# A decoder layer on eight cores: the order of splits, expert products and PSUM banks at the end of its second attention

## What was changed

The splits of experts 6 and 7 that stood among the steps of the eighth unit (`SPLIT_AT`, `SPLIT_LO_AT` of units 6 and 7) move behind it, to the points "end0", "end1", "tail1", "tail2" and "tail3". The last three weighted values no longer follow on one another: a quarter of expert 4's product goes into the last step, a quarter and the turn of the seventh unit stand between the first two, the other half between the second and the third, and expert 5 behind the third, ahead of the last turn. The fills `("G", 0)` and `("I", 0)` get banks 2 and 3 to themselves, so the others' turns in the two banks are counted without them. Expert 15 is finished in three parts (columns 0-1, 2, 3 of four) rather than in two halves, each with its own store. On VectorE the second half of wp's split stands behind the first maxima of the second attention, and the splits of experts 11 to 15 alternate with the multiplications of experts 8 to 12.

```diff
@@ -111,10 +111,11 @@
     for _k, _unit in enumerate(_units):
         for _part in range(_parts):
             FILL_AT.setdefault(POINTS[_i + _k * _parts + _part], []).append((_unit, _part, _parts))
-FILL_AT["tail0"] = [(("E", 4), 0, KD)]
-FILL_AT["tail1"] = [(("E", 4), _part, KD) for _part in range(1, KD)]
+FILL_AT[7, 5] = [(("E", 4), 0, KD)]
+FILL_AT["end0"] = [(("E", 4), 1, KD)]
+FILL_AT["end1"] = [(("E", 4), 2, KD), (("E", 4), 3, KD)]
 for _point, _units in (
-        ("tail2", [("X", 1)]), ("tail3", [("E", 5), ("E", 6)]), ("tail4", [("T", 1), ("E", 7)]),
+        ("end2", [("E", 5)]), ("tail2", [("X", 1)]), ("tail3", [("E", 6)]), ("tail4", [("T", 1), ("E", 7)]),
         ("tail5", [("R", 1)]), ("tail6", [("I", 1)])):
     FILL_AT[_point] = [(unit, 0, 1) for unit in _units]
 
@@ -122,28 +123,32 @@
 for _point, _units in FILL_AT.items():
     for _unit, _part, _parts in _units:
         if _part == _parts - 1:
-            _at = (POINTS + ["tail1"])[POINTS.index(_point) + 1] if _point in POINTS else _point
+            _at = POINTS[POINTS.index(_point) + 1] if _point in POINTS else _point
             EVACUATE_AT.setdefault(_at, []).append(_unit)
 FILL = [unit for units in FILL_AT.values() for unit, part, _ in units if part == 0]
 FILL_NO = {unit: i for i, unit in enumerate(FILL)}
 TURNED = [u for u in FILL if u[0] in "KVT"]
 LATER = [u for u in FILL if u[0] != "E"]
+OWN_BANK = {("G", 0): 2, ("I", 0): 3}
+RING = [u for u in FILL if u not in OWN_BANK]
 
 SPLIT_AT, SPLIT_LO_AT = {}, {}
 
 ON_POOL = {i for i, (piece, _) in enumerate(CHUNKS) if PIECES[piece][0].startswith("ctx")}
 for _unit, _piece in ((e, PIECE["expert", e]) for e in range(1, NH)):
 
-    _hi = {4: (2, 3, 4, 5), 5: (1, 4, 5, 5)}.get(_unit, (1, 2, 3, 5))
-    _lo = {4: ((4, 4), (4, 5), (5, 4), (5, 4)), 5: ((5, 4), (6, 4), (6, 5), (6, 5)), 6: ((7, 0), (7, 3), (7, 4), (7, 5)),
-           7: ("tail1", "tail1", "tail2", "tail2")}.get(_unit, ((_unit, 2), (_unit, 4), (_unit, 4), (_unit + 1, 1)))
+    _hi = {4: (2, 3, 4, 5), 5: (1, 4, 5, 5), 7: ("end0", "end0", "end1", "end1")}.get(_unit, (1, 2, 3, 5))
+    _lo = {4: ((4, 4), (4, 5), (5, 4), (5, 4)), 5: ((5, 4), (6, 4), (6, 5), (6, 5)), 6: ((7, 0), "tail1", "tail1", "tail1"),
+           7: ("tail2", "tail3", "tail3", "tail3")}.get(_unit, ((_unit, 2), (_unit, 4), (_unit, 4), (_unit + 1, 1)))
     for _c, _point, _chunk in zip(_hi, _lo, chunks_of(_piece)):
-        SPLIT_AT.setdefault((_unit, _c), []).append(_chunk)
+        SPLIT_AT.setdefault(_c if _unit == 7 else (_unit, _c), []).append(_chunk)
         SPLIT_LO_AT.setdefault(_point, []).append(_chunk)
 HALF_BANKS = (2, 3, 4, 7, 6, 5, 2, 3)
 FULL = list(range(NH, E))
 EBANKS = (0, 6, 4, 2)
-GATE_GROUPS = ((7, 0, range(0, 5)), (6, 0, range(5, 10)), (5, 0, range(10, 15)), (FILL_NO["R", 1] % 2, 0, range(15, E)))
+LAST_PARTS = ((0, 2), (2, 3), (3, 4))
+LAST_BANKS = (2, 2, 3, 0)
+GATE_GROUPS = ((7, 0, range(0, 5)), (6, 0, range(5, 10)), (5, 0, range(10, 15)), (RING.index(("R", 1)) % 2, 0, range(15, E)))
 
 
 def decoder_layer(nc, x_in, ctx_in, qkv_w, out_w, xqkv_w, xproj_w, router_w, expert_w, qk_bias, row_bias, decay,
@@ -438,7 +443,12 @@
             return slice(b * T, b * T + T)
 
         def fill_bank(unit):
-            return FILL_NO[unit] % 2
+            return OWN_BANK[unit] if unit in OWN_BANK else RING.index(unit) % 2
+
+        def fill_bank_free(eng, unit):
+
+            if unit not in OWN_BANK and RING.index(unit) >= 2:
+                filled(eng, RING[RING.index(unit) - 2])
 
         def score_bank(m, f2):
 
@@ -538,11 +548,10 @@
             while nxt[0] < len(PIECES):
                 load_next()
 
-            for half in range(2):
-                sp.wait_ge(e_add, add_no(E - 1) + 1 + half)
-                ks = slice(half * KD // 2, (half + 1) * KD // 2)
-                sp.dma_start(y_out[:, ks, :], acc[:, ks, :]).then_inc(y_st, 16)
-            sp.wait_ge(y_st, 32)
+            for part, (first, last) in enumerate(LAST_PARTS):
+                sp.wait_ge(e_add, add_no(E - 1) + 1 + part)
+                sp.dma_start(y_out[:, first:last, :], acc[:, first:last, :]).then_inc(y_st, 16)
+            sp.wait_ge(y_st, 16 * len(LAST_PARTS))
 
 
         @block.gpsimd
@@ -867,9 +876,14 @@
                     normalised(ln3, 0)
                 if (u, c) == after(ROUTE_AT, 2):
                     gate_exp(0)
+            for chunk in SPLIT_AT["end0"]:
+                split(chunk)
             attended_again_hi(NU - 2)
+            evacuate("end1")
+            for chunk in SPLIT_AT["end1"]:
+                split(chunk)
             attended_again_hi(NU - 1)
-            evacuate("tail1")
+            evacuate("end2")
             inverse_std(ln3, 1)
             normalised(ln3, 1)
             evacuate("tail3")
@@ -1125,7 +1139,6 @@
                                          in1=qx_hi[:, f, :], op0=ALU.mult, op1=ALU.subtract).then_inc(q_lo, 1)
             split_half("wp", 0, 0)
             evacuate("F10")
-            split_half("wp", 0, 1)
 
             def maximum(h):
                 dve.wait_ge(max_mm, h + 1)
@@ -1202,6 +1215,7 @@
                 maximum(j)
                 evacuate(f"M{j}")
             evacuate("M4")
+            split_half("wp", 0, 1)
             for n in range(NSTEP):
                 u, c = n // NC, n % NC
                 r, m = n % PR, CS[c]
@@ -1233,8 +1247,9 @@
             attended_again_lo(NU - 1)
             split_low_parts("tail1")
             evacuate("tail2")
+            split_low_parts("tail2")
             scale_shift(ln3, 1)
-            split_low_parts("tail2")
+            split_low_parts("tail3")
             evacuate("tail4")
             evacuate("tail5")
             largest_logits(1)
@@ -1253,30 +1268,28 @@
                     split_piece("expert", NH + e // 2)
                 dve.wait_ge(half_mm, e + 1)
                 multiply(add_no(e, 1), e, blocks(HALF_BANKS[e], width=T), tokens(1)).then_inc(half_mul, 1)
-            for e in range(NH + 3, NH + 6):
-                split_piece("expert", e)
             for e in FULL:
-                if e + 6 < E:
-                    split_piece("expert", e + 6)
+                if e + 3 < E:
+                    split_piece("expert", e + 3)
                 bk = EBANKS[(e - NH) % 4]
                 if e < E - 1:
                     dve.wait_ge(e_mm, e - NH + 1)
                     src = psum[:, bk:bk + 2, 0:2 * NTK].rearrange("p k (f t) -> p k f t", f=2)
                     multiply(add_no(e), e, src, slice(0, NTK)).then_inc(e_mul, 1)
 
-            for half in range(2):
-                dve.wait_ge(e_mm, len(FULL) + half)
+            for part, (first, last) in enumerate(LAST_PARTS):
+                dve.wait_ge(e_mm, len(FULL) + part)
                 for b in range(LB):
                     gates_spread(b, E - 1)
-                g = gateB[:, E - 1, :].unsqueeze(1).to_broadcast([P, 2, NTK])
-                ks = slice(2 * half, 2 * half + 2)
+                g = gateB[:, E - 1, :].unsqueeze(1).to_broadcast([P, last - first, NTK])
+                ks = slice(first, last)
                 i = add_no(E - 1)
                 need(dve, e_add, i - 1)
                 t = tmp[i % 2][:, ks, :]
-                src = psum[:, EBANKS[(len(FULL) - 1) % 4] + half, 0:2 * NTK].rearrange("p (f t) -> p f t", f=2)
-                dve.tensor_tensor(t, src, g, ALU.mult).then_inc(e_mul, 1)
-
-                dve.wait_ge(e_mul, len(FULL) + half)
+                src = psum[:, LAST_BANKS[first], 0:(last - first) * NTK]
+                dve.tensor_tensor(t, src.rearrange("p (f t) -> p f t", f=last - first), g, ALU.mult).then_inc(e_mul, 1)
+
+                dve.wait_ge(e_mul, len(FULL) + part)
                 dve.wait_ge(e_add, i)
                 dve.tensor_tensor(acc[:, ks, :], acc[:, ks, :], t, ALU.add).then_inc(e_add, 1)
 
@@ -1372,7 +1385,7 @@
                         lambda kd: (wop_hi[:, kd, :], wop_lo[:, kd, :]),
                         arriving("wo") if b == 0 else None).then_inc(out_mm, 1)
 
-            def expert(e, dst, cols, half_done=None, part=0, parts=1):
+            def expert(e, dst, cols, parts_done=None, part=0, parts=1):
                 hi, lo = ew[e % ESLOTS]
                 mm = None
                 for nb in range(KD):
@@ -1381,16 +1394,15 @@
                     n = slice(nb * P, nb * P + P)
                     mm = product(dst(nb), lambda kd: (hi[:, kd, n], lo[:, kd, n]),
                                  lambda kd: (nT_hi[:, kd, cols], nT_lo[:, kd, cols]))
-                    if half_done is not None and nb == KD // 2 - 1:
-                        mm.then_inc(half_done, 1)
+                    if parts_done is not None and nb + 1 in [last for _, last in LAST_PARTS[:-1]]:
+                        mm.then_inc(parts_done, 1)
                 return mm
 
             def fill(point):
                 for unit, part, parts in FILL_AT.get(point, []):
-                    i, bk, kind = FILL_NO[unit], fill_bank(unit), unit[0]
-
```

(29 more changed lines are left out.)

## What the kernel has to compute

```python
x = x + self_attention(layernorm(x), qkv_w, qkv_b, out_w, out_b, decay_alpha)  # (16, 100, 512), 16 heads of 32
x = x + cross_attention(layernorm(x), ctx_1024, W_qkv, W_proj, b_proj)         # ctx (16, 722, 512), 16 heads
x = x + mixture(layernorm(x), router_w, router_b, expert_w)

def mixture(tokens, router_w, router_b, expert_w):     # 16 experts of 512 x 512, 6 of them per token
    probs = softmax(tokens @ router_w.T + router_b)
    top_p, top_i = top_k(probs, 6)
    top_p = top_p / (sum(top_p) + 1e-10)
    gate = zeros(T, 16).at[arange(T)[:, None], top_i].add(top_p)
    acc = maximum(sum(gate), 1e-10)
    for e in range(16):
        out = out + x @ expert_w[e] * gate[:, e:e + 1]
    return out / acc[:, None] + 1e-10 * sum(top_p)
```

## Where the time went without the edit

| what | value |
| --- | --- |
| measured time, median of 3 (lowest) | 242.87 us (242.33) |
| span of the profiled execution, slowest core (all cores 234.6 to 240.7) | 240.7 us |
| TensorE matmul busy | 220.5 us, 92% |
| VectorE busy | 173.5 us, 72% |
| ScalarE busy | 152.9 us, 64% |
| GpSimd busy | 139.0 us, 58% |
| chain that ended last: TensorE, VectorE, ScalarE, DMA, GpSimd | 58%, 12%, 10%, 9%, 4% |
| idle before the router's products, 182.9 to 184.4 us | 1.51 us |

### Profiler output for the unedited kernel

One profiled execution on the slowest core, in us unless ns is written; L12 is line 12 of the kernel. 1 busy time (PEld: TensorE's weight loads), 2 busy tenths in 40 slices (PEclk: granted clock), 3 DMA queues, 4 the chain that ended last, 5 costly groups with the idle time before them and its releaser, 6 DMA issues.

```text
span 240.7 us, 6560 instructions; the slowest of 8 cores (234.6 to 240.7 us)
## 1 busy us (share of the span) xinstructions
PE 220.5 (92%) x2625; PEld 169.6 (70%) x2625; DVE 173.5 (72%) x315; ACT 152.9 (64%) x375; POOL 139.0 (58%) x135
## 2 busy tenths in 40 slices
PE   7399896999999979999999988988997999999993
PEld 3288444564577646766666656887787999999993
DVE  1758797388746457487897877899383989899443
ACT  2759699998484416788998988889132496333000
POOL 5079934425037005567886867669499745504992
PEclk9979999999999999999999999999799999999999
DMA  6999794406933991478496940001798044550001
GB/s 176 310 270 323 263 313 138 146 31 225 208 53 81 136 205 48 72 197 136 171 231 104 354 162 3 3 3 41 187 338 276 3 172 147 217 174 3 0 3 68
DMA packets 11802, 36.03 MB, mean 150 GB/s; under 512 B 4018, under 2 KB 7858, under 8 KB 8826
## 3 DMA queue, kind: packets, MB, share of 16 engines
q1 hardware_dynamic: 11772, 35.62, 52.9%
HBM read 30.14 MB, written 0.42 MB: 127 GB/s over the span
## 4 chain that ended last, share of the span: by engine, by line
PE 58%; DVE 12%; ACT 10%; DMA 9%; POOL 4%; issue 4%; SPq 1%; ACTq 0%; DVEq 0%; POOLq 0%
PE psum L1294 46%; DMA raw<-xqkv_w 5%; DMA raw<-qkv_w 4%; POOL P_lo L618 3%; DVE negm L1133 3%; PE psum L1495 3%; ACT probs L745 2%; PE psum L1553 2%; ACT wx_hi L665 2%; PE psum L1521 2%; ACT P L856 1%; DVE ew_lo L902 1%; ACT P_hi L854 1%; DVE wqkv_lo L902 1%; POOL att L612 1%
## 5 line engine op out<-in xcount | busy, mean ns | idle before, releaser
L618 POOL TENSOR_TENSOR P_lo<-P,P_hi 128x400 f16<-128x400 f32 (+1 forms) x48 | 50.9, 1070 | 33.6 <-ACT P L856 33.5
L1294 PE MATMUL psum<-nT_hi,ew_lo 128*128 128x100 f16 (+1 forms) x384 | 68.2, 224 | 0.0
L1294 PE MATMUL psum<-nT_lo,ew_hi 128*128 128x100 f16 (+1 forms) x384 | 68.2, 224 | 0.0
L1294 PE MATMUL psum<-nT_hi,ew_hi 128*128 128x100 f16 (+1 forms) x384 | 68.1, 224 | 0.0
L902 DVE SCALAR_TENSOR_TENSOR ew_lo<-raw,ew_hi 128x512 f16<-128x512 f32 x64 | 49.6, 824 | 0.1
L665 ACT ACTIVATE ew_hi<-raw 128x512 f16<-128x512 f32 x64 | 37.2, 633 | 11.0 <-DMA raw<-expert_w 10.1
L1294 PEld LDWEIGHTS psum<-nT_hi,ew_hi 128*128 128x128 f16 x384 | 38.1, 99 | 0.1
L1294 PEld LDWEIGHTS psum<-nT_lo,ew_hi 128*128 128x128 f16 x384 | 38.1, 99 | 0.1
L1294 PEld LDWEIGHTS psum<-nT_hi,ew_lo 128*128 128x128 f16 x384 | 38.1, 99 | 0.0
L632 POOL TENSOR_TENSOR acc<-acc,tmp 128x400 f32<-128x400 f32 (+1 forms) x15 | 24.3, 1623 | 20.5 <-DVE tmp L1025 18.8
L1133 DVE TENSOR_REDUCE negm<-psum 100x1 f16<-100x722 f32 x32 | 28.9, 908 | 8.6 <-PE psum L1495 8.1
(11 more groups left out here) (165 smaller groups left out, 510.9 us busy)
## 6 DMA issues: line engine op xcount, KB each, us to landing
raw<-expert_w SPq DMA_DIRECT2D x16, 1024.0 KB, 6.9
raw<-xqkv_w SPq DMA_DIRECT2D x3, 1024.0 KB, 10.2
raw<-ctx SPq DMA_DIRECT2D x4, 722.0 KB, 9.5
KS<-k_hi SPq DMA_DIRECT2D x16, 180.5 KB, 4.7
raw<-qkv_w SPq DMA_DIRECT2D x2, 1024.0 KB, 11.6
KS<-k_lo SPq DMA_DIRECT2D x8, 180.5 KB, 5.8
raw<-qkv_w SPq DMA_DIRECT2D x2, 512.0 KB, 6.3
raw<-out_w SPq DMA_DIRECT2D x1, 1024.0 KB, 6.8
```

The lines of the kernel that those rows point to most:

```text
L618: pool.tensor_tensor(P_lo[r][0:m, 0:HB * T], P32[n % len(P32)][0:m, :], P_hi[r][0:m, 0:HB * T], ALU.subtract).then_inc(p_los, 1)
L1294: mm = pe.matmul(dst, a, b, start=(n == 0), stop=(n == 3 * KD - 1), skip_group_check=parts > 1)
```

## Timing with the edit

Run time went up by 1.0%.

The changed kernel took 244.07 us (median of 4 executions, 243.09 to 245.28), the kernel before 242.6 us on the same occasion; the ratio is 1.0105 with a 95% interval of 1.006 to 1.0149. Ratios compare fast executions alone, while the medians also hold slow ones (259.03 us once in the kernel before), so a ratio is not the quotient of the two medians beside it. Forecast were 240.8 us. So it came out slower, by more than its interval and against the forecast.

The account below looks back on a forecast made before the run. TensorE was taken to bound the kernel where the change acts. Gains of 1.0, 0.8, 1.5 and 0.5 sum to 3.8 us, less 1.8 charged, net 2.0: 240.8 us, 8 times in 10 between 238.6 and 242.8.

Parts of the forecast that it names:

- The step that failed: From the unbroken 43.58 us TensorE piece to the end: only TensorE's losses before it and work behind the last product count.
- The second half of the split of the projection's weight wp: Start of second attention: two 1.20 us VectorE splits ahead of the maxima, put behind them, free about 1.0 us.
- The waits of the eighth unit: Eighth unit: residual's turn waits 0.68 us, attended tokens' turn 0.66; own bank and later place give about 0.8 us.
- The half clock of 3.10 us: During expert 4's products the clock stands at 0.50 for 3.10 us; full clock gives 1.5 us back.
- the 1.51 us of idle time ahead of the router: TensorE's idle time before the router, 1.51 us, may stay; no gain was counted for it.
- The price of the moved splits and of expert 5 ahead of the last turn: Third normalisation to router: added low splits cost about 2 us, some idle time returns with expert 5 ahead; charged 1.8 us.
- The rival named against the forecast: Before last turn: TensorE idles over 3 us, expert 7 half speed, splits cost 4 us; near 243.5 us; no separate chance.
- The shorter last add: Kernel's end: last multiply and add, 0.57 us each, shrink to a quarter of the columns, giving 0.5 us.

## Looking back

### Why the prediction was wrong

**The main cause.** The new order of VectorE's last splits is what made the kernel slower. Put into the kernel before by itself it cost 0.81% (243.59 us against 241.78; interval 0.49% to 1.14%), and with it alone taken out of the changed kernel the ratio fell from 1.0105 to 1.0021. Before, the splits of experts 11 to 14 ran in one lump, 0.61 us each, while GpSimd had nothing to do. Now four splits follow each multiplication, and the multiplication is what starts GpSimd's add. Split and add exclude each other: the four splits take 4.17 us and the add 2.26, where 2.54 is seen beside an add cut short and 1.89 for an add without splits. VectorE then needs 4.99 us for an expert and TensorE 4.11, so the stage ends by VectorE and GpSimd, while TensorE is done 3.6 us ahead of the last add on the profiled core. With the adds cut to 8 of 200 columns the four splits fell to 2.54 us and the pace went back to TensorE's 4.11.

The Trainium skill's page "SBUF — State Buffer", in its sections "SBUF: two separate sides" and "Who interferes with whom", says the same of the pair: VectorE and GpSimd share one pair of SBUF ports, the pair is "an exclusive lock, not a bandwidth split", and a VectorE instruction with two SBUF inputs contends with a GpSimd one that reads SBUF, one with at most one SBUF input, outside the modes that use both ports, does not. The traces agree: the split, with both inputs in SBUF, went from four in 2.54 us beside the short adds to four in 4.17 beside the full ones, and the multiplication, whose first input is in PSUM, took 0.98 to 0.99 us with or without an add beside it.

**The step that failed.** The prediction let only what TensorE loses ahead of the last stage count, since one TensorE piece of 43.58 us closed the old chain, and set nothing for the last stage but the shorter last add. It did not price the one edit that touches that stage, the splits by turns with the multiplications. What it missed could be read beforehand: in the old trace two splits beside GpSimd's work took 2.44 us, and twelve without it 7.30; and GpSimd's seven adds, 16.22 us end to end, were done only 0.7 us before TensorE's last product.

**The second half of the split of the projection's weight wp, moved behind the first maxima of the second attention, put at 1.0 us.** Right, and slightly more: TensorE's wait there fell from 1.48 to 0.28 us on every core, and this part alone, put into the kernel before, gave a ratio of 0.9961 (0.993 to 0.9991).

**The waits of the eighth unit, put at 0.8 us.** Right up to the unit's end: its values are normalised 0.90 us earlier after the first turn (transposition) of the maxima, at the second attention's start (81.49 against 82.39, medians of eight cores).

**The half clock of 3.10 us, put at 1.5 us, and the 1.51 us of idle time ahead of the router.** These were read from one core, the slowest, and belonged to it: on the other seven cores of the same execution the clock stayed at 1.00 through that stretch, and the longest stop ahead of the router on any of them was 0.2 us. Here is another core of the kernel before, at the same products (stretch, busy us by engine, granted clock, DMA share, GB/s):

```profile
168.40:171.40 3.00, 3.00 (x40) 2.27 (x38) 1.72 (x5) 0.65 (x2) 2.38 (x3) 1.00 0.92 314
```

So these 1.5 us were to be had on one core of eight, and the sum was too high by about as much for the median core. The time of the slowest core could hardly fall by them either: the next core, with neither loss, spans 240.4 us against 240.7.

**The price of the moved splits and of expert 5 ahead of the last turn, put at 1.8 us.** Somewhat low: from the eighth unit's values to the router's logits the median core needs 2.7 us more than before, to the second gates 2.1 more. TensorE idled for about 2 us in one piece, on most cores ahead of the last turn (2.13 on the profiled one) and on two of them ahead of expert 6, and on seven of eight cores the clock then fell to 1.2 GHz (0.61 granted over the 4.40 us of expert 7 and the router on the profiled core). The fall alone cost some 1.6 us up to the logits: of the four cores with about the same idle time, ahead of the last turn alone, the three that fell have them at 95.65 to 95.82 us after the first turn of the maxima, the one that kept full clock at 94.12.

But the logits did not set what follows on most cores. The core at full clock starts expert 8's multiplication at 123.59 us after that turn, no earlier than the others (median 123.57): on it, as on five of the eight cores, GpSimd's first add for the second sequence follows its sums of the first one within 0.2 us, so these sums set the start, and the gates only on the other three.

The rival named against the forecast (over 3 us of idle time ahead of the last turn, the clock falling again, expert 7 at half speed, the moved splits at their full 4 us, an end near 243.5 us) came true in the clock and in expert 7, and in its idle time on two cores of eight (3.5 us in two pieces). That its time is close to the measured one is luck, since it says nothing of the last stage, where most of the loss arose.

With the lump put back the whole remaining change measures 1.0021 (0.9978 to 1.0064), against 0.9961 for wp's split alone, so the new order of the eighth unit and its successors seems to cost about as much as wp's split gives; the two intervals just overlap. The three parts of expert 15 and the fills' own banks were not taken out by themselves.

Which part of that order costs it is only half settled. With the lump, and expert 5's product put back behind the output projection, the clock held on six of eight cores and the logits came 1.5 us earlier than with the lump alone, yet the time did not fall (1.0013). There too GpSimd's sums of the first sequence set the start of the second sequence's on five of eight cores. They end later than in the kernel before, though the splits that slow one of them to 3.51 us do so before as well, on six cores of eight. Why they end later stays open: GpSimd starts them when the first sequence's gates have landed, and no run changed that.

**The shorter last add, put at 0.5 us.** Not seen in the changed kernel, since GpSimd's last add ends later than TensorE. With GpSimd's adds cut to 8 of 200 columns VectorE's last add was done 0.8 us after TensorE's last product; the kernel before needed 1.2 to 1.4.

### What to carry to other kernels

Where two engines exclude each other, work that is harmless in a lump, while the other one rests, can pace a stage once it alternates with the instruction that starts the other one: price a reordering by who runs beside it and not only by the order. Before a loss in a trace enters a sum, look whether the other cores have it too. And shortening one engine's chain moves the end only until the next engine's fixed work is reached, so add that work up first.

### What was not expected of the hardware

Between cores that run the same program in one execution the granted clock in a given stretch differed. Before, one core of eight fell to 0.50 behind the eighth unit and seven stayed at 1.00; after, seven of eight fell behind the idle time ahead of expert 6 or of the last turn, and one, with 2.03 us of idle time as well, stayed at 1.00. And what one split loses to one add is nearly the whole add: one split took up to 2.37 us in the changed kernel, 0.68 alone, beside an add of 1.89. Which of the two loses is not always the same: behind expert 8's multiplication in the kernel before, four splits passed in 2.48 us and the add beside them took 4.07, though there too the first split started 0.16 us ahead of the add. What decides it no run here shows.
